# Second experts of a two-layer cross-attention and expert kernel: the bias rows' load, the gate weights and extra products on TensorE

**Profile.** One profiled execution on the slowest core, in us unless ns is written; L12 is line 12 of the kernel. 1 busy time (PEld: TensorE's weight loads), 2 busy tenths in 40 slices (PEclk: granted clock), 3 DMA queues, 4 the chain that ended last, 5 costly groups with the idle time before them and its releaser, 6 DMA issues. The chain is left out here.

```text
span 1043.3 us, 17013 instructions
## 1 busy us (share of the span) xinstructions
PE 840.6 (81%) x4784; PEld 680.7 (65%) x4784; DVE 646.4 (62%) x1841; ACT 398.3 (38%) x1078; POOL 376.2 (36%) x416
## 2 busy tenths in 40 slices
PE   0775777633889987999943999994499999999995
PEld 0544344312545556999942888883399999999995
DVE  5784888897648776876655788877434333343331
ACT  1431221203863324666623445441143433434331
POOL 7573000000212325766424544302534344443421
PEclk9997555556899999999975899997699999999998
DMA  7004032321263002666733667235411111111100
GB/s 233 12 21 104 26 69 46 58 38 36 81 242 162 1 1 59 186 177 179 152 105 109 207 225 256 65 142 199 126 33 37 37 42 32 43 37 37 41 17 21
DMA packets 62014, 96.38 MB, mean 92 GB/s; under 512 B 18703, under 2 KB 50128, under 8 KB 60458
## 3 DMA queue, kind: packets, MB, share of 16 engines
q1 hardware_dynamic: 37831, 61.60, 18.1%
q0 software_dynamic: 10688, 29.27, 10.3%
q10 hardware_dynamic: 13408, 4.47, 1.9%
HBM read 63.81 MB, written 28.66 MB: 89 GB/s over the span
## 5 line engine op out<-in xcount | busy, mean ns | idle before, releaser
L2003 PEld LDWEIGHTS f_bank<-f_xT,ctx_sb 128*128 128x128 f32 x1248 | 147.5, 194 | 4.1 <-issue 2.2
L2003 PE MATMUL f_bank<-f_xT,ctx_sb 128*128 128x128 f32 x1248 | 147.9, 277 | 1.6 <-ACT f_xT L1939 1.6
L2018 PE MATMUL f_bank<-l_w,ctx_sb 128*128 x624 | 141.0, 379 | 0.0
L2018 PEld LDWEIGHTS f_bank<-l_w,ctx_sb 128*128 128x128 f32 x624 | 115.6, 190 | 14.1
L2106 DVE TENSOR_TENSOR xres<-f_bank,f_b 128x256 f32<-128x256 f32 x39 | 16.6, 425 | 168.4 <-PE f_bank L2018 168.4
L1401 POOL DMA_INDIRECT rows<-ys,slot x64 | 65.3, 1020 | 88.2 <-DVE xres L1581 44.6
L1893 POOL DMA_INDIRECT out<-xres,f_row_out x39 | 39.2, 1005 | 156.2 <-DVE xres L2109 156.2
L1939 ACT ACTIVATE f_xT<-f_bank,f_lgb 128x128 f32<-128x128 f32 x78 | 31.4, 453 | 165.5 <-PE f_bank L1991 165.5
L1086 PEld LDWEIGHTS e_bank<-e_buf,e_xT 128*128 128x128 f32 x640 | 76.2, 195 | 1.0
L1086 PE MATMUL e_bank<-e_buf,e_xT 128*128 128x128 f32 x640 | 76.4, 279 | 0.0
L856 POOL DMA_INDIRECT rows<-xn,e_gidx x56 | 55.1, 983 | 26.1 <-issue 14.0
(11 more groups left out here) (360 smaller groups left out, 1786.6 us busy)
## 6 DMA issues: line engine op xcount, KB each, us to landing
l_w<-in_l_w SPq DMA_DIRECT2D x13, 1024.0 KB, 10.2
ys<-e_arena SPq DMA_DIRECT2D x20, 512.0 KB, 3.6
xres<-in_x SPq DMA_DIRECT2D x4, 1024.0 KB, 9.4
e_w<-in_w SPq DMA_DIRECT2D x1, 4096.0 KB, 13.5
xr<-xres SPq DMA_DIRECT2D x8, 512.0 KB, 4.0
xn<-rows SPq DMA_DIRECT2D x6, 512.0 KB, 2.9
l_w<-in_l_w SPq DMA_DIRECT2D x1, 3072.0 KB, 9.6
e_w<-in_w SPq DMA_DIRECT2D x1, 2048.0 KB, 17.5
```

What stands on the lines that cost most here:

```text
L2003: ins = pe.matmul(bank[4 * u + f // 4][:, (f % 4) * P:(f % 4 + 1) * P], w1_now[:, kb, f * P:(f + 1) * P], xT[u][:, kb, :], start=(kb == 0) ...
L2018: ins = pe.matmul(bank[4 * u + RES][:, 0:D], hT[u][:, f, :], flat2(flat2b(w2[:, f:f + 1, bass.ds(e, 1), :])), start=(f == 0), stop=(f == F ...
```

**Timings so far.**

| what | value |
|---|---|
| median of 3 runs | 1047.46 us (1045.19 to 1052.25) |
| profiled execution, its own time | 1045.05 us |
| its span in the profile | 1043.3 us |
| mean granted clock of TensorE | 0.876 of full speed |
| TensorE busy, matmul | 840.6 us (81%) |
| VectorE busy | 646.4 us (62%) |
| ScalarE busy | 398.3 us (38%) |
| GpSimd busy | 376.2 us (36%) |

**Reference program.**

```python
def _L1_ffn_ref(input_features, centroids, ln_g, ln_b, w1, b1, w2, b2):
    E, D, F = (8, 256, 1024)
    x = input_features.reshape(-1, Df)                 # 4096 x 256
    aff = x @ centroids.T
    assign = jnp.argmax(aff, axis=1)
    order = jnp.argsort(assign)
    xs = x[order]
    es = assign[order]
    alpha = jax.nn.sigmoid(jnp.take_along_axis(aff[order], es[:, None], axis=1))
    y = jnp.zeros_like(xs)
    for e in range(nE):
        h = _layernorm(xs, ln_g[e], ln_b[e])
        h = jax.nn.relu(h @ w1[e].T + b1[e])
        ye = xs + h @ w2[e].T + b2[e]
        y = y + jnp.where((es == e)[:, None], ye, 0.0)
    out_sorted = alpha * y + (1.0 - alpha) * xs
    inv = jnp.argsort(order)
    return out_sorted[inv].reshape(Bf, Sf, Df)

# the last step of reference()
x = x + _L1_ffn_ref(_layernorm(x, axis=-1), ...)
```

**Change tried.** It changes three things in `phase_moe1`. The load of `b2` is asked for when the fourth gather (`x_in[3]`) has landed; before, when the store of `side` had. The step that adds one to the exponential, and the reciprocal after it, come ahead of the steps on the second square root, with the counts of the semaphores renumbered. And TensorE makes products of the identity with the constants, in four places between its own, into a bank of PSUM that is written anew by the first tile. The waits on `w_in` are as they were.

```diff
-        REFINED, VARIED, SCALED, REFINED2, ALL_PARTS = 3, 6, 7, 16, 19
+        REFINED, VARIED, SCALED, WEIGHED, REFINED2, ALL_PARTS = 3, 6, 7, 14, 17, 19
...
-            sp.wait_ge(q["side_out"], 16)
+            sp.wait_ge(x_in[3], 16)
             sp.dma_start(b2[:, :, :].rearrange("p e n -> p (e n)"), a["L1_ffn_b2"].rearrange("e n -> (e n)").partition_broadcast(P)).then_inc(w_in, 16)
...
             step(pool.tensor_copy(nm1, nmr[:, :]))
+            pool.wait_ge(q["exp2"], 1)
+            step(pool.tensor_scalar(alpha, alpha, 1.0, None, ALU.add))
             refined(3)
             pool.wait_ge(q["recip"], 4)
             step(pool.tensor_tensor(rs2, rstd[:, :], t0, ALU.mult))
             step(pool.tensor_tensor(nm2, shift, t0, ALU.mult))
-            pool.wait_ge(q["exp2"], 1)
-            step(pool.tensor_scalar(alpha, alpha, 1.0, None, ALU.add))
...
+            def keep_busy(n, cols=512):
+
+                for _ in range(n):
+                    pe.matmul(bank[0][:, 0:cols], ident, cst[:, 0:cols], start=True, stop=True)
+
+            keep_busy(6)
+            pe.wait_ge(q["hot_e"], 1)
+            keep_busy(2)
             pe.wait_ge(q["hot_p"], 1)
             for t in range(NT):
                 if t % CHUNK == 0:
+                    if t:
+                        keep_busy(1, 256)
                     pe.wait_ge(q["hot_l"], t // CHUNK + 1)
                 ins = pe.matmul(index_ps[:, 0:NTL1], lo_hot[:, t, :], hi_hot[:, t, :],
                                 start=(t == 0), stop=(t == NT - 1))
             ins.then_inc(q["used"], 1)
+            keep_busy(6)
             pe.wait_ge(q["slot"], 2)
...
             dve.reciprocal(t0, tt).then_inc(q["recip"], 1)
+            dve.wait_ge(q["part"], WEIGHED)
+            dve.reciprocal(side[:, :, 4], alpha).then_inc(q["side"], 1)
...
             low_bits(0)
             low_bits(1)
-            dve.wait_ge(q["part"], ALL_PARTS)
-            dve.reciprocal(side[:, :, 4], alpha).then_inc(q["side"], 1)
             low_bits(2)
```

**After the run.** Slower: a run takes 0.84% more time than it did.

| | before | after |
|---|---|---|
| median of 11 runs each | 1046.73 us | 1056.57 us |
| lowest to highest | 1042.50 to 1052.49 us | 1052.54 to 1058.92 us |
| ratio, 95% interval | | 1.0084 [1.0058, 1.0109] |
| span of the profiled execution | 1043.3 us | 1051.2 us |
| first record of VectorE in the second experts | 719.08 us | 719.57 us |

By the ratio the changed kernel is slower by 0.84%, some 8.8 us; the two medians lie 9.8 us apart. The two profiled executions differ by 7.9 us: 7.4 us (331.6 less 324.2) lie in the function that was changed, the second experts; 0.5 us had come before it.

A forecast was written before the change was run, and what follows sets the result against it. The prediction took one chain of waits, ended by the bias rows, to bind, not TensorE. Rows landing 7.9 us later, with 2.3 us of clock gain not won, were summed to 7.5 us longer: 1055 us, range 1050 to 1060 us.

The forecast's parts named there:

- What bounds the stretch: Up to the first tile, a chain of waits binds, not TensorE; a shift of its first product shifts the end.
- The late load: Bias rows, asked for after the fourth gather (ending near 747.1 us), land near 752.1 us, 7.9 us later, on the chain.
- The way to no slowdown: Bias-row load takes 3 us, fourth gather lands 2 us sooner, clock stays up (2.3 us): about 1049 us.
- The gate weights made ahead: Before the store: 1.15 us step leaves the path, a little returns on other engines, first gathers move up some 0.6 us.
- The dense products: On TensorE before the first tile: 2.3 us to be had, but not won, as the clock will have fallen again.
- The sum of 7.5 us: Whole kernel: 7.5 us longer, 0.7%, with the bias rows 7.9 us later and the 2.3 us not won.

**Why the prediction was right, and which term was off.**

The main cause of the slowdown is the wait of ScalarE and VectorE for the output bias rows. The change asks for these rows when the fourth gather has landed, while both engines still wait for all three of their loads, these rows among them, ahead of the first tile; ScalarE's wait grew from 17.76 to 26.00 us and stands on the chain that ended last, while VectorE's, 8.20 us, is new. With that one line of the change alone, the kernel took 1054.43 us, 1.0073 [1.0048, 1.0098] of the time before; with that line alone undone (the rows asked for when the store of the five numbers has landed) the changed kernel took 1044.88 us, 0.9967 [0.9946, 0.9988] of it; and with the load as late but waited for only at its first reader it took 1041.52 us, 0.9944 [0.9925, 0.9964] of it. In the function that was changed, the second experts, the last two kernels took the same time, 321.0 us, the changed one 331.6 us. The waits of the two engines were only taken away together.

The steps, one by one:

- **What bounds the stretch.** The prediction said that a chain of waits does, and that TensorE runs without gaps behind it, so that a shift of the first tile is a shift of the end. So it was: counted from VectorE's first record in the changed function (at 719.08 us before and 719.57 us after), the third tile began 7.5 us later (49.42 against 41.95 us), and the end of the span came 7.4 us later (331.6 against 324.2 us).
- **The late load.** The prediction put the landing of the bias rows 7.9 us later, by a fourth gather that ends near 747.1 us and a load of 5.07 us. The gather ended at 747.41 us and the load took 5.54 us; counted from that first record the rows landed 8.2 us later (33.4 against 25.2 us). The way to no slowdown supposed that the load, no longer beside the first gathers, takes 3 us; it was no shorter there. It was the gathers that gained: VectorE took up the first tile's rows 2.4 us sooner (23.1 against 25.5 us), but the tile then waited.
- **The gate weights made ahead.** The prediction gave the first gathers 0.6 us, as a little of the moved step's 1.15 us would come back on other engines; they were issued 0.67 us earlier (20.20 against 20.87 us after that first record). The store of the five numbers was issued 1.0 us earlier; the rest was lost because VectorE's row indices, and no longer the store, released the first gather. GpSimd's step moved ahead of the steps on the second square root, but the reciprocal after it runs on VectorE right behind them (731.20 us), ahead of the tables that lead to those indices.
- **The dense products.** This is the term that was off in size. The prediction held that nothing of the 2.3 us between a slow and a fast first tile would be won, since the clock would have fallen by then. It had fallen: TensorE was idle for 11.33 us ahead of the tile, and the granted clock was 0.50 (1.2 GHz) from 748 us on. But it rose to 1.00 (2.4 GHz) 2.7 us after the tile's first product, before only 4.3 us after it, and the tile's products took 5.16 us instead of 5.89 us. That the dense products brought these 0.7 us is not shown: in three kernels without them the same products took 5.83, 5.89 and 6.39 us, and the 5.16 us come from a single profiled execution.

The sum of 7.5 us stands 0.4 us under the 7.9 us of its one large term, and the prediction does not say what takes them off. The function took 7.4 us more: 8.2 us by the later landing, less some 0.7 us by the shorter first tile. The cause was as foretold; that the two sums agree to a tenth is in part luck. The whole kernel lost 8.8 us by the ratio (1.0084, 6.1 to 11.4 us by the interval) and 9.8 us by the medians; what lies beyond the function's 7.4 us is not placed.

The Trainium skill's page "DMA: Bandwidth & Descriptors", section "Rules for kernel authors", advises to issue a DMA early and wait on its semaphore late, and to give a DMA a semaphore of its own. The runs agree: issued late and waited for early, the load cost 10.6 us, and a count of its own, waited for at its first reader, took them away (331.6 to 321.0 us from VectorE's first record in the function to the end).

The Trainium skill's page "TensorE: Matmul & The Clock Gate", Part 1, says that "the default state is throttled, and activity releases the throttle". The traces agree: from 722 to 735 us the mean granted clock was 0.50 in the kernel before, without the dense products, and 0.89 in the changed one.

**What to carry to other kernels.**

When a load is moved later, look at every wait that counts it, not only at its first reader: a shared count makes all who wait for any of its loads wait for the last. Products that keep the clock up paid here where the real work followed close behind them: the first tile's products took 3.87 instead of 5.83 us. After 11.3 us of idle the clock had fallen again. So take away the wait between them and the real work first, and then see that they do not hold it up themselves, as they did here by 0.9 us.

**What the runs showed of the hardware.**

- Here a step of GpSimd that began during a long VectorE operation with two inputs ended only just behind it. Timeline of the kernel before, and then of the kernel after, where the step that adds one to the exponential stands in that place:

```profile
727.76 1.46 DVE L2058 TENSOR_TENSOR xres<-f_lohi,cst 128x1248 bf16<-128x1248 f32 x1
727.99 1.34 POOL L1852 TENSOR_TENSOR lnt<-lnt 128x32 f32<-128x32 f32 x1
```

```profile
728.25 1.46 DVE L2069 TENSOR_TENSOR xres<-f_lohi,cst 128x1248 bf16<-128x1248 f32 x1
728.48 1.37 POOL L1869 TENSOR_SCALAR f_sm<-f_sm 128x32 f32<-128x32 f32 x1
...
729.94 0.25 POOL L1852 TENSOR_TENSOR lnt<-lnt 128x32 f32<-128x32 f32 x1
```

The same operation of line 1852 takes 1.34 us in one place and 0.25 us in the other. So the moved step cost little in its new place, since line 1852 got 1.1 us back there, and the store of the five numbers gained nearly all of the 1.15 us that the step had taken in its old place, 1.0 us (issued 14.6 instead of 15.6 us after VectorE's first record in the function). The Trainium skill's page "SBUF — State Buffer", section "Who interferes with whom", says that a VectorE instruction with two inputs in SBUF contends with a GpSimd instruction that reads SBUF; these rows agree with it.

- The load of the bias rows (1 MB) and the first gather did not slow each other alike. The first gather, from the start of its issue to the first use of its rows, took 4.64 us in the kernel before (739.95 to 744.59 us) and 4.20 us in the changed kernel with the load asked for early, where that load had been issued just ahead of it, and 2.86 to 2.88 us in the four kernels that ask for the load behind the fourth gather. The load itself took 5.07 and 4.93 us in the first two and 5.2 to 5.5 us in the other four, where another gather had been issued just ahead of it.
